# An attention-and-FFN block on eight cores: the loop's order laid anew, and the bias loads put behind the rows of maxima in SyncE's queue

## The chip, the cores and the metric

The kernel runs on one Trainium2 chip, on all 8 of its cores at once. Each core computes one batch element of 512 tokens; nothing is exchanged between cores. The metric is the device time in microseconds (us) of the slowest core, lower being better. A profiled execution gives in addition a trace of every core; the page and the rows shown here are those of core 7, the slowest.

## The reference

A block with adaptive layer norm, attention with 16 heads and a small mixture of experts, per batch element (512 x 128):

```python
mod = (_silu(L0_c) @ L0_wmod).reshape(L0_c.shape[0], 6, 1, -1)   # sa, ca, ga, sb, cb, gb
h = _layernorm(x) * (1 + ca) + sa
q, k, v = shape(h @ Wq), shape(h @ Wk), shape(h @ Wv)            # 16 heads of 64
scores = einsum('bhqd,bhkd->bhqk', q, k)
weights = softmax(scores + position_bias, axis=-1)               # bias by bucketed distance
x = x + ga * ((weights @ v) @ Wo)
h = _layernorm(x) * (1 + cb) + sb
x = x + gb * (top-1 of two experts(h) + shared expert(h))
```

The kernel reaches float32 accuracy with 16-bit matmuls: each operand is split into a high part and a low part (names in _hi and _lo), and each product is three matmuls.

## The kernel before

The 16 heads are worked off as 8 **pairs** (n = 0 to 7). Every engine has its own program, written out in the order in which it runs; engines meet only at semaphores. Pairs 1 to 6 make the loop (`for it in range(1, LAST)`, LAST is 7); pair 0 stands ahead of it and pair 7, cut into halves, behind it. The iteration of pair `it` mixes steps of several pairs:

- TensorE projects pair it+2 (`project(n, 0)`, `(n, 1)`, `(n, 2)`: query, key, value; L1299 to L1312).
- **Rough scores** (`rough_scores(n, t)`, L1370), four tiles t per pair, are a first, coarse product of queries and keys. VectorE takes the row maxima of each tile (`tops(n, t)`, L1012, one reduction over 128x1024), TensorE turns the maxima (`turn_tops`, L1409), ScalarE writes them as a row (`max_rows_out`, L765, here called MR), and SyncE copies that row by two DMAs of 1 KB into the score operand `op_b` (`max_rows_in`, L440). `max_rows_in(n)` waits for MR of pair n.
- **Scores** (`scores(it, hh, kt)`, L1388 and L1399; two heads hh, four key tiles kt) go into one of two PSUM banks. ScalarE takes the exponentials, those outside the diagonal band straight to SBUF (L733), the band in place in PSUM (L735). VectorE then multiplies the band by the exponential of the position bias (`band(it, hh, kt)`, L1022). A score tile waits until the band two tiles earlier has left its bank, so `scores(it, 0, 2)` waits for `band(it, 0, 0)`.
- The factors of that product, `exp_bias`, 308 KB per pair, are loaded by one DMA per pair, `biases_in(n)` (L409), on SyncE's queue. `band(n, 0, 0)` is the one that waits for it (semaphore `bias_in`).
- GpSimd forms the low parts of the probabilities (L584), TensorE multiplies by the values (`attend`, L1432 to L1434), VectorE normalises (`scaled_context`, L1062, L1069), and TensorE turns the result and multiplies it by Wo (`turn_context` L1498, `out_product` L1504).

SyncE's queue holds nearly all DMAs of the loop: per iteration the biases of the next pair, weights (`load_pair`, and the FFN blocks of L511), the rows of maxima, and `spread` (six DMAs of 128 KB that lay a projected pair out as score operands, L452 to L462). SyncE issues them one after another; where one waits for a semaphore, all behind it wait.

## Time and profile before

| | |
|---|---|
| median of 3 runs | 140.82 us (140.04 to 154.92) |
| the profiled execution's own time | 141.19 us |
| span of its slowest core (core 7) | 139.4 us |
| spans of the eight cores | 137.7 to 139.4 us |
| TensorE (PE) busy | 129.7 us, 93% |
| VectorE (DVE) busy | 111.3 us, 80% |
| GpSimd (POOL) busy | 88.9 us, 64% |
| ScalarE (ACT) busy | 86.6 us, 62% |

The span runs from the first to the last instruction of a core; the 1.8 us by which the execution's own time is longer lies around it. Of the two chip halves, cores 4 to 7 are some 1 us slower than cores 0 to 3 at the same granted clock of 1.0. Busy time is an average over stages that have different limits: the loop lies between about 33 and 100 us of the span.

### The profile page before, as it was taken

The page shows a single profiled execution, that of the slowest core. Times are in us where ns is not written, and L with a number is a line of the kernel's source. Part 1 is how long each engine was busy: PE and PEld are TensorE (multiplying, and loading weights), DVE is VectorE, ACT ScalarE, POOL GpSimd, SP SyncE. Part 2 cuts the span into 40 slices and gives each one's busy share as a digit, 9 for nine tenths or more (in the row PEclk, how much of TensorE's full clock was granted, in tenths as well). Part 3 has the DMA queues.
Part 4 walks back from the last instruction along what each step waited for, and adds up shares of the span by engine and source line. Part 5 has one row for each costly group of instructions (what it writes and reads, how often), then busy time and mean ns, then how long its engine had stood idle before and what let it go on. Part 6 is the DMA issues. An engine that isn't in the chain of part 4 may idle for free.

```text
span 139.4 us, 4128 instructions; the slowest of 8 cores (137.7 to 139.4 us)
## 1 busy us (share of the span) xinstructions
PE 129.7 (93%) x1480; PEld 79.4 (57%) x1480; DVE 111.3 (80%) x256; ACT 86.6 (62%) x268; POOL 88.9 (64%) x116
## 2 busy tenths in 40 slices
PE   6998987979999999999999999999979989999990
PEld 2253342437466547356546654754748768799990
DVE  0847976997989998998998999898466478887772
ACT  4226365875766768477666865896837563677750
POOL 1416025797589869588968976997999964053110
PEclk9999999999999999999999999999999999999999
DMA  4994799977754785793692388289200000000011
GB/s 110 240 192 136 194 165 209 220 153 168 98 120 110 154 140 113 173 134 52 135 221 41 83 163 152 51 186 203 38 0 5 5 0 0 5 2 2 7 38 38
DMA packets 11925, 14.82 MB, mean 106 GB/s; under 512 B 1472, under 2 KB 8032, under 8 KB 11904
## 3 DMA queue, kind: packets, MB, share of 16 engines
q1 hardware_dynamic: 11616, 14.33, 50.5%
q10 hardware_dynamic: 288, 0.23, 0.8%
q8 instruction: 12, 0.20, 0.6%
q14 instruction: 9, 0.07, 0.2%
HBM read 7.69 MB, written 0.55 MB: 59 GB/s over the span
## 4 chain that ended last, share of the span: by engine, by line
PE 72%; DVE 10%; DMA 6%; ACT 4%; issue 3%; SPq 1%; POOL 1%; DVEq 0%; ACTq 0%; POOLq 0%
PE twin L1388 7%; PE twin L1399 7%; PE twin L1254 5%; PE twin L1432 5%; PE twin L1433 4%; PE twin L1434 4%; PE twin L1370 4%; DMA exp_bias<-bias_scratch 4%; PE twin L1504 2%; PE twin L1299 2%; PE twin L1707 2%; PE twin L1498 2%; DMA far_scratch<-far_stage 2%; PE twin L1682 2%; PE twin L1704 2%
## 5 line engine op out<-in xcount | busy, mean ns | idle before, releaser
L584 POOL TENSOR_TENSOR probs_lo<-probs 128x512 f16<-128x512 f32 x55 | 56.8, 1047 | 15.6 <-DVE probs L1022 14.1
L1012 DVE TENSOR_REDUCE row_max<-twin 128x2 f32<-128x1024 f32 x28 | 34.0, 1218 | 1.0 <-PE twin L1370 1.0
L733 ACT ACTIVATE probs<-twin 128x294 f32<-128x294 f32 (+2 forms) x84 | 22.6, 308 | 13.9 <-PE twin L1399 13.7
L1022 DVE TENSOR_TENSOR probs<-twin,exp_bias 128x218 f32<-128x218 f32 (+1 forms) x56 | 23.5, 427 | 7.0 <-ACT twin L735 5.8
L1432 PE MATMUL twin<-v_hi,probs 128*128 128x65 f16 x224 | 23.1, 194 | 0.0
L1433 PE MATMUL twin<-v_lo,probs 128*128 128x64 f16 x224 | 23.1, 193 | 0.0
L1434 PE MATMUL twin<-v_hi,probs_lo 128*128 128x65 f16 x224 | 23.0, 193 | 0.0
L1432 PEld LDWEIGHTS twin<-v_hi,probs 128*128 128x128 bf16 x224 | 20.6, 97 | 4.0 <-issue 1.8
L1388 PE MATMUL twin<-op_a 128*128 128x512 f16 x56 | 21.2, 379 | 1.7 <-DVE probs L1022 1.0
L735 ACT ACTIVATE twin<-twin 128x218 f32<-128x218 f32 (+1 forms) x56 | 22.1, 395 | 0.0
L1433 PEld LDWEIGHTS twin<-v_lo,probs 128*128 128x128 bf16 x224 | 20.5, 99 | 2.2
L1399 PE MATMUL twin<-op_b 81*128 81x512 f16 x56 | 21.3, 380 | 0.0
L1434 PEld LDWEIGHTS twin<-v_hi,probs_lo 128*128 128x128 f16 x224 | 20.5, 97 | 0.0
L740 ACT ACTIVATE parts<-twin 128x512 f16<-128x512 f32 x16 | 9.5, 598 | 8.6 <-PE twin L1301 8.1
L876 ACT ACTIVATE probs<-twin,tables 128x256 f32<-128x256 f32 x24 | 11.2, 477 | 5.3 <-PE twin L1685 5.3
L1370 PE MATMUL twin<-parts 64*128 64x512 f16 x56 | 10.9, 386 | 0.1
L1254 PE MATMUL twin<-idle 128*128 128x512 bf16 x26 | 9.6, 509 | 1.2 <-DVE idle L948 1.2
L1230 DVE TENSOR_TENSOR probs_lo<-probs 128x256 f16<-128x256 f32 x20 | 8.4, 433 | 2.5 <-ACT probs L876 2.5
L1370 PEld LDWEIGHTS twin<-parts 64*128 64x128 f16 x56 | 2.7, 92 | 12.9 <-DVE row_max L1012 7.2
L525 POOL TENSOR_TENSOR rstd<-var_eps,minus_half 128x2 f32<-128x2 f32 x4 | 3.0, 756 | 10.8 <-DVE var_eps L898 10.8
L1388 PEld LDWEIGHTS twin<-op_a 128*128 128x128 f16 x56 | 5.4, 97 | 7.1 <-issue 4.8
L532 POOL TENSOR_TENSOR w_lo<-w_raw,wqk_hi 128x256 f16<-128x256 f32 x8 | 5.4, 674 | 6.3 <-ACT wqk_hi L687 6.3
(177 smaller groups left out, 312.5 us busy)
## 6 DMA issues: line engine op xcount, KB each, us to landing
op_a<-parts SPq DMA_DIRECT2D x32, 128.0 KB, 2.5
w_raw<-in_w SPq DMA_DIRECT2D x13, 256.0 KB, 4.4
exp_bias<-bias_scratch SPq DMA_DIRECT2D x8, 308.0 KB, 5.7
op_b<-parts SPq DMA_DIRECT2D x16, 128.0 KB, 2.4
x<-in_x SPq DMA_DIRECT2D x1, 256.0 KB, 3.2
w_raw<-in_w SPq DMA_DIRECT2D x2, 128.0 KB, 5.3
op_b<-const_keyrows SPq DMA_DIRECT2D x1, 256.0 KB, 7.4
wmod<-in_wmod SPq DMA_DIRECT2D x1, 256.0 KB, 6.9
```

Of the source, the lines that this page charges most:

```text
L584: pool.tensor_tensor(probs_lo[:, o:o + S], probs[:, o:o + S], probs[:, o:o + S].bitcast(BF16)[:, 1:2 * S:2], ALU.subtract).then_inc(lo_poo ...
L733: outside = act.activation(probs[:, o + a:o + b], st_bank(kt)[:, a:b], ACT.Exp)
L735: act.activation(st_bank(kt)[:, q0:q1], st_bank(kt)[:, q0:q1], ACT.Exp).then_inc(exp_band, 1)
L1012: dve.reduce_max(row_max[:, t:t + TPB + 1:TPB], s_twin(n, t)[:, :].rearrange("p (h c) -> p h c", c=S), AXX).then_inc(top_done, 2)
L1022: dve.tensor_tensor(probs[:, o + q0:o + q1], st_bank(kt)[:, q0:q1], exp_bias[:, g2 - c0:g2 - c0 - (q1 - q0):-1], ALU.mult).then_inc(band_d ...
L1254: pe.matmul(o[:, :], idle[:, 0:P], idle[:, :], start=True, stop=True)
L1370: pe.matmul(s_bank(n, t, hh)[:, :], parts[head, q:q + P], parts[head, part(n, K_HI)], start=True, stop=True).then_inc(tops_done, 1)
L1388: pe.matmul(st_bank(kt)[:, :], keys, queries, start=True, stop=False)
L1399: pe.matmul(st_bank(kt)[:, :], keys, queries, start=False, stop=True).then_inc(scores_done, 1)
L1432: pe.matmul(pv_bank(n, hh)[:, o:o + DK + 1], p_hi, vh, start=kt == 0, stop=False)
L1433: pe.matmul(pv_bank(n, hh)[:, o:o + DK], p_hi, vl, start=False, stop=False)
L1434: mm = pe.matmul(pv_bank(n, hh)[:, o:o + DK + 1], probs_lo[:, pcol:pcol + P], vh, start=False, stop=kt == TPB - 1)
```

## The change

No instruction is added or removed on any engine; they are put in another order.

- **SyncE**: each iteration begins with `max_rows_in(it + 1)`, which waits for MR; `biases_in(it + 1)` comes behind it, then `spread`, then the weights. Before, the biases and a pair of weights came ahead of that wait.
- **TensorE**: `rough_scores(it + 1, 1)` moves from the end of the iteration before to the start of this one, so three of the four tiles (1, 2, 3) lie in the iteration ahead of their pair. `project`, `attend`, `scores` and `turn_context` change places around it. The matmul that spreads the gates (L1626) moves behind the first two score tiles of the last pair.
- **VectorE**: `tops(it + 1, 1)` stands between `scaled_context` and `band(it, 0, 0)`; one tops and one low part move behind the bands. `gate_out_weights` moves behind two bands of the last pair.
- **ScalarE**: one projection copy moves ahead of an exponential, `context_out` behind the last two. **GpSimd**: one block of FFN low parts moves one iteration ahead.

```diff
--- before.py
+++ after.py
@@ -499,13 +499,12 @@
             load_pair(4)
             for it in range(PAIRS):
                 if it < LAST:
+                    max_rows_in(it + 1)
                     biases_in(sp, it + 1)
+                if it + 2 < PAIRS:
+                    spread(it + 2)
                 if it + 5 < PAIRS:
                     load_pair(it + 5)
-                if it < LAST:
-                    max_rows_in(it + 1)
-                if it + 2 < PAIRS:
-                    spread(it + 2)
                 for k in FFN_LOADS.get(it, ()):
                     cols = slice(W1 + k * PAIR_COLS, W1 + (k + 1) * PAIR_COLS)
                     sp.dma_start(w_raw[:, cols], ins["w"][:, cols]).then_inc(ffn_in[k], 16)
@@ -620,8 +619,8 @@
                     pair_weights_lo(it + 3)
                 if it == LAST - 2:
                     ffn_weights_lo(0)
+                    ffn_weights_lo(1)
                 if it == LAST - 1:
-                    ffn_weights_lo(1)
                     ffn_weights_lo(2)
                 lower_parts(it, 1)
             ffn_weights_lo(3)
@@ -800,9 +799,10 @@
             v_hi_part(2)
             for it in range(1, LAST):
                 project = it + 2 < PAIRS
-                exponentials(it, 0, (0, 1))
+                exponentials(it, 0, (0,))
                 if project:
                     pair_hi_part(it + 2, 0)
+                exponentials(it, 0, (1,))
                 if it + 3 < PAIRS:
                     qk_weights_hi(it + 3)
                 if it == LAST - 1:
@@ -817,8 +817,8 @@
                 exponentials(it, 1, (1,))
                 if project:
                     v_hi_part(it + 2)
+                exponentials(it, 1, (2, 3))
                 context_out(it - 1)
-                exponentials(it, 1, (2, 3))
                 if it == 5:
 
                     act.wait_ge(gate_diff, 1)
@@ -1097,19 +1097,19 @@
             v_lo_part(1)
             band(0, 1, 2)
             band(0, 1, 3)
-            tops(2, 1)
             v_lo_part(2)
             for it in range(1, LAST - 1):
                 scaled_context(it - 1, 0)
                 if it == 3:
                     gates_from_mod()
+                tops(it + 1, 1)
                 band(it, 0, 0)
+                pair_lo_part(it + 2, 0)
                 band(it, 0, 1)
                 tops(it + 1, 2)
-                pair_lo_part(it + 2, 0)
                 band(it, 0, 2)
+                band(it, 0, 3)
                 tops(it + 1, 3)
-                band(it, 0, 3)
                 pair_lo_part(it + 2, 1)
                 scaled_context(it - 1, 1)
                 band(it, 1, 0)
@@ -1118,16 +1118,16 @@
                 band(it, 1, 2)
                 v_lo_part(it + 2)
                 band(it, 1, 3)
-                tops(it + 2, 1)
 
             n = LAST - 1
             scaled_context(n - 1, 0)
+            tops(LAST, 1)
             band(n, 0, 0)
             band(n, 0, 1)
             tops(LAST, 2)
             band(n, 0, 2)
+            band(n, 0, 3)
             tops(LAST, 3)
-            band(n, 0, 3)
             scaled_context(n - 1, 1)
             for kt in range(TPB):
                 band(n, 1, kt)
@@ -1196,9 +1196,10 @@
                 dve.tensor_tensor(x[:, HALVES[half]], x[:, HALVES[half]], scaled, ALU.add).then_inc(y_done, 1)
 
             scaled_context(LAST - 1, 0)
+            last_band(0, 0, 0)
+            last_band(0, 0, 1)
             gate_out_weights()
-            for kt in (0, 1, 2):
-                last_band(0, 0, kt)
+            last_band(0, 0, 2)
             last_lower_part(0, 0)
             scaled_context(LAST - 1, 1)
             for kt in (0, 1, 2):
@@ -1585,48 +1586,44 @@
             scores(0, 1, 1)
             project(1, 2)
             scores(0, 1, 2)
-            rough_scores(2, 1)
             scores(0, 1, 3)
             attend(0, 0)
             project(2, 2)
             FRONT, BACK = range(TPB // 2), range(TPB // 2, TPB)
             for it in range(1, LAST):
                 more = it + 2 < PAIRS
+                rough_scores(it + 1, 1)
                 scores(it, 0, 0)
+                if more:
+                    project(it + 2, 0)
                 scores(it, 0, 1)
                 if it >= 2:
                     out_product(it - 2)
                 rough_scores(it + 1, 2)
-                if more:
-                    project(it + 2, 0)
                 scores(it, 0, 2)
+                scores(it, 0, 3)
                 attend(it - 1, 1, FRONT)
-                scores(it, 0, 3)
                 rough_scores(it + 1, 3)
                 if more:
                     project(it + 2, 1)
+                scores(it, 1, 0)
                 attend(it - 1, 1, BACK)
-                scores(it, 1, 0)
                 turn_tops(it + 1)
                 scores(it, 1, 1)
                 if more:
+                    project(it + 2, 2)
                     rough_scores(it + 2, 0)
-                if more:
-                    project(it + 2, 2)
-                turn_context(it - 1)
                 scores(it, 1, 2)
                 attend(it, 0, FRONT)
                 scores(it, 1, 3)
-                if more:
-                    rough_scores(it + 2, 1)
+                turn_context(it - 1)
                 attend(it, 0, BACK)
 
+            last_scores(0, 0, 0)
+            last_scores(0, 0, 1)
             pe.wait_ge(diag_done, 3)
             pe.wait_ge(ctx_out, LAST - 1)
             pe.matmul(TURN[:, 0:3 * P], ones[:, :], gate_diag[:, :], start=True, stop=True).then_inc(spread_gate, 1)
-
-            last_scores(0, 0, 0)
-            last_scores(0, 0, 1)
             out_product(LAST - 2)
             last_scores(0, 0, 2)
             attend(LAST - 1, 1, FRONT)
```

SyncE, the boundary between two iterations of the loop (here into pair 3's rows of maxima; the boundaries up to pair 7 read alike). `exp_bias` is the bias load, `op_b<-max_row` the rows of maxima, `op_a` and `op_b<-parts` the spread:

```order
 L462 DMA op_b<-parts 64x1024 [waits qkv_lo]
 L462 DMA op_b<-parts 64x1024
-L511 DMA w_raw<-in_w 128x512
-L409 DMA exp_bias<-bias_scratch 128x2x308
+L419 DMA w_raw<-in_w 128x512
+L510 DMA w_raw<-in_w 128x512
 L440 DMA op_b<-max_row 1x4x128 [waits mrow_done]
 L440 DMA op_b<-max_row 1x4x128
+L409 DMA exp_bias<-bias_scratch 128x2x308
 L452 DMA op_a<-parts 64x1024 [waits qkv_hi]
```

The bias load stood ahead of the wait for MR (`mrow_done`) and now stands behind it and behind the two copies of the rows.

VectorE before, from the end of pair 3's iteration into pair 4's; `bias_in4` is the semaphore of pair 4's bias load, `row_max` the tops, `probs<-twin0,exp_bias` the bands:

```order
L1022 TENSOR_TENSOR probs<-twin0,exp_bias 128x218 [waits exp_band]
L1012 TENSOR_REDUCE row_max<-twin1 128x2 [waits tops_done]
L1062 RECIPROCAL recip<-twin2 128x4 [waits norm_done,pv_done]
L1069 TENSOR_TENSOR ctx_n<-twin2,recip 128x4x64 [waits ctxT_done,recip_done]
L1022 TENSOR_TENSOR probs<-twin0,exp_bias 128x218 [waits exp_band,bias_in4]
L1022 TENSOR_TENSOR probs<-twin0,exp_bias 128x308 [waits exp_band]
L1012 TENSOR_REDUCE row_max<-twin1 128x2 [waits tops_done]
L1034 TENSOR_TENSOR parts<-twin2,parts 128x512 [waits qkv_hi]
```

The same place after the change:

```order
L1022 TENSOR_TENSOR probs<-twin0,exp_bias 128x218 [waits exp_band]
L1062 RECIPROCAL recip<-twin2 128x4 [waits norm_done,pv_done]
L1069 TENSOR_TENSOR ctx_n<-twin2,recip 128x4x64 [waits ctxT_done,recip_done]
L1012 TENSOR_REDUCE row_max<-twin1 128x2 [waits tops_done]
L1022 TENSOR_TENSOR probs<-twin0,exp_bias 128x218 [waits exp_band,bias_in4]
L1034 TENSOR_TENSOR parts<-twin2,parts 128x512 [waits qkv_hi]
L1022 TENSOR_TENSOR probs<-twin0,exp_bias 128x308 [waits exp_band]
L1012 TENSOR_REDUCE row_max<-twin1 128x2 [waits tops_done]
```

The reduction that stood ahead of `scaled_context` now stands between it and the band that waits for the bias load; the low part of the projection stands right behind that band.

## Rows read from the trace of the kernel before

**Rows 1.** Page, part 2: granted TensorE clock in 40 slices, in tenths.

```profile
PEclk9999999999999999999999999999999999999999
```

**Rows 2.** Busy us by stretch: PE, PEld, DVE, ACT, POOL; clock, DMA share, GB/s.

```profile
69.82:81.31 11.49, 11.49 (x146) 6.69 (x145) 10.57 (x21) 8.39 (x28) 9.33 (x11) 1.00 0.59 123
```

**Rows 3.** Page, part 5: line, operation xcount | busy, mean ns | idle before.

```profile
L1012 DVE TENSOR_REDUCE row_max<-twin 128x2 f32<-128x1024 f32 x28 | 34.0, 1218 | 1.0 <-PE twin L1370 1.0
L1399 PE MATMUL twin<-op_b 81*128 81x512 f16 x56 | 21.3, 380 | 0.0
```

**Rows 4.** SyncE's own waits: us in total, times, longest.

```profile
SPq L440 <- ACT max_row L765: 30.4, 8, 5.4
```

**Rows 5.** Timeline of SyncE's queue: start us, us, line, operation, count.

```profile
28.58 1.31 SPq L440 DMA_DIRECT2D op_b<-max_row  x2
58.92 0.45 SPq L409 DMA_DIRECT2D exp_bias<-bias_scratch  x1
64.39 1.32 SPq L440 DMA_DIRECT2D op_b<-max_row  x2
65.76 1.60 SPq L452 DMA_DIRECT2D op_a<-parts  x2
75.88 1.70 SPq L440 DMA_DIRECT2D op_b<-max_row  x2
```

**Rows 6.** The bias load by tile, core 7: all eight loads.

```profile
DMA to landing us min/median/max: 5.2/5.7/7.0
```

**Rows 7.** DMA issues of 82.2 to 87.3 us: KB each, us to landing.

```profile
exp_bias<-bias_scratch SPq DMA_DIRECT2D x1, 308.0 KB, 5.2
```

**Rows 8.** DMA issues of 17.5 to 18.1 us.

```profile
exp_bias<-bias_scratch SPq DMA_DIRECT2D x1, 308.0 KB, 5.6
```

**Rows 9.** The bias load by tile, core 0: all eight loads.

```profile
DMA to landing us min/median/max: 4.6/5.5/6.8
```

**Rows 10.** Weight loads of 256 and 128 KB by tile, core 7.

```profile
DMA to landing us min/median/max: 3.0/4.4/8.0
```

**Rows 11.** Timeline of VectorE: start us, us, line, operation [idle before].

```profile
23.41 0.39 DVE L1022 TENSOR_TENSOR probs<-twin,exp_bias 128x218 f32<-128x218 f32 x1 [1.06 <-DMA exp_bias<-bias_scratch]
35.42 0.76 DVE L1022 TENSOR_TENSOR probs<-twin,exp_bias 128x218 f32<-128x218 f32 x2
46.35 0.80 DVE L1022 TENSOR_TENSOR probs<-twin,exp_bias 128x218 f32<-128x218 f32 x2
69.82 0.80 DVE L1022 TENSOR_TENSOR probs<-twin,exp_bias 128x218 f32<-128x218 f32 x2
71.74 0.69 DVE L1034 TENSOR_TENSOR parts<-twin,parts 128x512 f16<-128x512 f32 x1
92.79 0.80 DVE L1022 TENSOR_TENSOR probs<-twin,exp_bias 128x218 f32<-128x218 f32 x2
102.69 0.67 DVE L1143 TENSOR_TENSOR op_b<-twin,exp_bias 128x218 f32<-128x218 f32 x2
```

**Rows 12.** Timeline of ScalarE: MR in iterations 4 and 6.

```profile
75.60 0.25 ACT L765 ACTIVATE max_row<-twin 8x128 f16<-8x128 f32 x1
97.36 0.25 ACT L765 ACTIVATE max_row<-twin 8x128 f16<-8x128 f32 x1
```

**Rows 13.** Timeline of TensorE: score, attend and rough tiles in iteration 4, and two waits.

```profile
59.41 0.38 PE L1388 MATMUL twin<-op_a 128*128 128x512 f16 x1 [0.33 <-DVE probs L1022]
70.91 0.38 PE L1388 MATMUL twin<-op_a 128*128 128x512 f16 x1
71.34 0.19 PE L1432 MATMUL twin<-v_hi,probs 128*128 128x65 f16 x1
72.07 0.38 PE L1388 MATMUL twin<-op_a 128*128 128x512 f16 x1
72.60 0.39 PE L1370 MATMUL twin<-parts 64*128 64x512 f16 x2
103.46 0.28 PE L1456 MATMUL twin<-op_a 128*128 128x256 f16 x1 [0.78 <-DVE op_b L1143]
```

## The prediction

> **What bounds the kernel now.** I read the busy time by stretch first. Between the first bands of pairs 4 and 5, one iteration, TensorE is busy for 11.49 of 11.49 us, VectorE for 10.57, GpSimd for 9.33 and ScalarE for 8.39 [rows 2]. So in the loop TensorE bounds the kernel, VectorE is 0.9 us behind, and no order of the same instructions can make a steady iteration much shorter than 11.49 us. The granted clock is at its full level in all 40 slices [rows 1], so there is nothing to be won from the clock either. What a new order can do is take away TensorE's few waits, or make new ones.
>
> Then I read the waits of SyncE's queue, since most of what moves there are DMAs. SyncE stands 30.4 us in eight waits of up to 5.4 us before the rows of maxima, for MR on ScalarE [rows 4]. In the timeline of that queue the bias load of pair 4 is issued at 58.92 and the rows of maxima, which have to wait, at 64.39 [rows 5]: the load has a start of 5.5 us on that wait. It takes 5.2 to 7.0 us from issue to landing, 5.7 in the median of eight [rows 6], and is used by the first band of its pair, at 69.82 for pair 4 [rows 11], 10.9 us after its issue. That is how it stays hidden. Only pair 0's first band is seen to wait for it: VectorE sat idle for 1.06 us until 23.41 [rows 11]. The reader is to see in these rows that the load needs half an iteration, and that it is hidden because it stands ahead of the wait.
>
> **The load behind the wait (the term that counts).** After the change the load is issued when MR is done and both copies of the rows have gone out. From rows of now: MR starts at 75.60 [rows 12], SyncE goes on at 75.88 [rows 5], 0.28 us later; from the first copy at 64.39 to the next DMA at 65.76 are 1.37 us [rows 5]; then the landing, L. The band that waits starts with the landing. From that band to the next MR: now 69.82 to 75.60, 5.78 us [rows 11, 12]. In the new order this stretch is as long. Its way leads over the third rough tile, which now starts 2.78 us after the band (72.60 [rows 13]), and behind which projection, score tile, attend half and turn of the maxima are the same work in another order. New: the second band stands behind a low part, so both first bands and the low part take 0.3 + 0.6 + 0.4 us (steps of the timeline; 0.69 with its overlap for the low part, 0.80 for two bands [rows 11]); with 0.2 us to TensorE the fourth score tile starts 1.5 us after the band, takes 0.43 (70.91 to 71.34), the attend half 0.73 (71.34 to 72.07), and the switch to a rough tile 0.1 (72.07 + 0.43 to 72.60) [rows 13]: 2.76 us. So the loop gets a second circle, over the DMA: 5.78 + 0.28 + 1.37 + L = **7.43 us + L per iteration**. It decides from L = 4.06 us on, where it equals 11.49.
>
> L is bounded by rows. Seen for this load: 5.2 us at least on core 7 [rows 6], 4.6 at least on core 0, a core of the faster half [rows 9], 7.0 at most [rows 6]. Below that stands the smallest landing of a weight load, 3.0 us [rows 10]; it has at most 256 KB, the bias load 308. In its new place the load has no weights ahead of it, and the spread right behind it. Nearest are the load with nothing behind it, 5.2 [rows 7], and that of the head, which has pieces of a spread behind it, 5.6 [rows 8]. I take 5.4, so 12.83 us per iteration, and keep 4.6 and 7.0 as ends.
>
> The Trainium skill (DMA: Bandwidth & Descriptors, section Anatomy of one DMA) gives, for DMAs issued by GpSimd, a fixed 2.0 us plus bytes over 436 GB/s. By that the estimate for 308 KB is 2.7 us, and the circle would be 10.1 us, shorter than TensorE's work; that is rival 1. The rows of this load speak against it with twice that.
>
> **The sum**, by the first band of each pair. Pair 1: it now starts at 35.42 [rows 11]. The reduction over 128x1024 that is put ahead of it takes 1.2 us [rows 3], so it starts at 36.6. Its own load is not late yet: rows of maxima at 28.58 [rows 5], + 1.37 + 5.4 = 35.4. Pair 2: MR 5.8 us later at 42.4, + 0.28 + 1.37 + 5.4 = 49.4, now 46.35 [rows 11]: 3.1 us later. Pairs 3 to 6: four circles of 12.83, 51.3 us, so pair 6 at 100.8, now 92.79. Pair 7: with no projections in iteration 6, band to MR is 92.79 to 97.36 [rows 11, 12], 4.57 us, so 4.57 + 0.28 + 1.37 + 5.4 = 11.6 us later, 112.4; now 102.69. That is **9.7 us** later. The tail behind that band keeps its length, since what feeds it was done during the wait.
>
> **The other edits, at nothing or little.** Rows of maxima first: the matmul that would wait for them, line 1399, shows no idle time in 56 [rows 3], so sending them earlier saves nothing. The rough tile and the other moves on TensorE: the same work, and TensorE waits for VectorE anyway once the circle decides. Without that cover they shift 1.2 us once, into pair 1, as above. The weights come behind the spread: pair it+5's are first used two iterations on, at least 11.49 us later, and no weight load took more than 8.0 [rows 10]. The moved copy on ScalarE and the FFN block on GpSimd lie on engines that are idle for 3.1 and 2.2 us of an iteration [rows 2]. The gating behind two bands: the third score tile of pair 7 waited 0.78 us on VectorE [rows 13]; with the gating's product no longer ahead some 0.3 us of that could go, but the late load covers it.
>
> So 141.19 + 9.7 = 150.9 us against the profiled execution's own time, which lies 0.37 above the median of 140.82: **150.5 us**. Each 0.1 us of L counts six times, 0.6 us: L = 4.6 gives 145.7, L = 7.0 gives 160.1.
>
> **Rivals.**
> 1. *The load is short enough.* If without weights ahead of it L falls below 4.06 us, TensorE stays the bound. For it: it has the queue to itself for 0.5 us, and the page's formula. Against it: it never took below 5.2 on this core [rows 6], also with nothing behind it [rows 7]. Then only the 1.2 us ahead of pair 1's band are added: 142.4, or 142.0 on the median. Chance 0.11.
> 2. *Faster.* The load is in time and TensorE loses waits. Before three of four rough tiles TensorE loses 0.1 us behind a score tile; in the new order they follow attend halves and a projection. If the gap belongs to that pair of forms, 3 x 6 x 0.1 = 1.8 us go, with 0.33 and 0.78 from waits for bands [rows 13]: 2.9 us, 138.3, or 137.9 on the median. It decides if L stays below 4.06 minus 0.3, since the iteration is then shorter. Against it speaks the same as against rival 1. Chance 0.02.
> 3. *The spread slows the load.* Six DMAs of 128 KB are issued right behind it and share its DMA engines. If that costs as much as weights on both sides, L is 7.0 [rows 6] and the time 160. Against it: pieces of a spread behind the head's load left it at 5.6 [rows 8]. Chance 0.05.
>
> The same page (section Rules for kernel authors) advises to issue a DMA early and to wait for it late. The trace agrees: pair 4's load had 10.9 us for the 5.7 it needs, and the change takes about 7 of them away.
>
> **How the numbers follow.** The forecast, that the circle over the load paces the loop, has 0.82; its own range is 145.7 (L 4.6) to 155 (L 6.1 on average over five loads). 144 to 155 leaves out most of rival 1, rival 2 and rival 3, under 2 in 10. A measurement of this kernel tells about 2% from no change, 138.0 to 143.6. Slower by more: the forecast and rival 3, 0.87, of which 0.01 goes to small L: 0.86. Within 2%: rival 1 and that, 0.12. Faster: 0.02.
>
> **What would show it.** Right: VectorE idle 1 to 2.5 us before the first band of pairs 2 to 7 with the bias load as releaser; the load issued about 1.4 us after the first copy of the rows; first bands 12.4 to 13.5 us apart instead of 11.49; TensorE waiting about 1 us per iteration for VectorE's band. Wrong step by step: L below 4.6 in its new place; MR coming more than 1 us earlier behind the first band than 5.78; pair 1's band not 1.2 us later. All is wrong if first bands stay 11.5 us apart.

## The result and the profile after

The changed kernel takes **146.38 us** in the median of four runs (145.97 to 148.48), the kernel before 140.54 in the four beside them: a ratio of 1.042, 95% interval 1.035 to 1.049. It is slower by 4%. (Ratios and intervals, here and below, leave out executions in which one half of the chip ran slower at a lower clock; medians and ranges include them.) The forecast was 150.5, with a range of 144 to 155: the sign and, at four of six pairs, the mechanism came out; the size was 4 us too large.

The profiled execution takes 146.05 us; its slowest core is now core 3. The page's parts 1, 2 and 4, and of part 5 the rows of the bands and of the score tiles (busy us, mean ns, then idle time just before them and its releaser):

```profile
span 144.3 us, 4128 instructions; the slowest of 8 cores (138.8 to 144.3 us)
PE 129.5 (90%) x1480; PEld 81.3 (56%) x1480; DVE 112.8 (78%) x256; ACT 86.8 (60%) x268; POOL 88.8 (62%) x116
PEclk9999999999999999999999999999999999999999
...
PE 55%; DMA 14%; DVE 13%; issue 6%; ACT 6%; SPq 3%; DVEq 0%; ACTq 0%
...
L1022 DVE TENSOR_TENSOR probs<-twin,exp_bias 128x218 f32<-128x218 f32 (+1 forms) x56 | 23.6, 426 | 10.1 <-DMA exp_bias<-bias_scratch 5.5
L1389 PE MATMUL twin<-op_a 128*128 128x512 f16 x56 | 21.3, 381 | 6.8 <-DVE probs L1022 6.1
```

TensorE has the same work (129.5 us; 129.7 before) at the same full clock as in [rows 1]; the span has grown around it. VectorE is idle for 5.5 us until a bias load lands, and TensorE for 6.1 us until VectorE's bands have emptied a bank. Most of that is one wait handed on: with no late load, in run 1 below, TensorE still waits 1.9 us for bands. In the chain that ended last, DMA holds 14%.

The first bands in VectorE's timeline, which answer to [rows 11] (start us, us, instruction, idle before it):

```profile
35.26 0.38 DVE L1022 TENSOR_TENSOR probs<-twin,exp_bias 128x218 f32<-128x218 f32 x1
48.91 0.39 DVE L1022 TENSOR_TENSOR probs<-twin,exp_bias 128x218 f32<-128x218 f32 x1 [2.37 <-DMA exp_bias<-bias_scratch]
61.69 0.37 DVE L1022 TENSOR_TENSOR probs<-twin,exp_bias 128x218 f32<-128x218 f32 x1
74.67 0.39 DVE L1022 TENSOR_TENSOR probs<-twin,exp_bias 128x218 f32<-128x218 f32 x1 [1.70 <-DMA exp_bias<-bias_scratch]
86.79 0.39 DVE L1022 TENSOR_TENSOR probs<-twin,exp_bias 128x218 f32<-128x218 f32 x1 [0.83 <-DMA exp_bias<-bias_scratch]
98.67 0.77 DVE L1022 TENSOR_TENSOR probs<-twin,exp_bias 128x218 f32<-128x218 f32 x2 [0.59 <-DMA exp_bias<-bias_scratch]
```

These are pairs 1 to 6. Pairs 2, 4, 5 and 6 wait for their load; pair 3 does not, and pair 7's band, at 108.3, doesn't either. The circle of the prediction can be followed once around, from pair 3's band at 61.69 to pair 4's at 74.67. MR on ScalarE (the row that answers to [rows 12]), the copies of the rows and the bias load on SyncE (those that answer to [rows 5]), and on TensorE the score tiles that wait for the band, with the rough tiles before them:

```profile
67.37 0.25 ACT L764 ACTIVATE max_row<-twin 8x128 f16<-8x128 f32 x1
```

```profile
67.65 1.32 SPq L440 DMA_DIRECT2D op_b<-max_row  x2
69.01 0.46 SPq L409 DMA_DIRECT2D exp_bias<-bias_scratch  x1
```

```profile
73.90 0.39 PE L1371 MATMUL twin<-parts 64*128 64x512 f16 x2
75.20 0.38 PE L1389 MATMUL twin<-op_a 128*128 128x512 f16 x1 [0.91 <-DVE probs L1022]
76.18 0.38 PE L1389 MATMUL twin<-op_a 128*128 128x512 f16 x1 [0.39 <-DVE probs L1022]
```

From band to MR are 5.68 us (predicted 5.78), to SyncE 0.28, the two copies 1.36 (predicted 1.37). The load is issued at 69.01 and its band starts at 74.67, 5.66 later. TensorE loses 0.91 us for that band and another 0.39 for the second one, which now stands behind a low part.

The landing times of the load by tile on core 3, the slowest, and on core 6, the fastest of the same execution:

```profile
DMA to landing us min/median/max: 3.3/4.6/6.3
```

```profile
DMA to landing us min/median/max: 3.3/4.0/4.5
```

They answer to [rows 6] and [rows 9]. Where the load takes 4.0 us in the median (core 6), pair 7's first band comes 68.8 us after pair 1's; where it takes 4.6 and once 6.3 (core 3), 73.0 us after it. The other 1.3 us between their spans of 138.8 and 144.3 us is an earlier start of core 6.

### The profile page after: what moved, and what is told of

It is laid out like the page before. It is cut to its first block, busy times and chain, and to the rows that moved or that the text cites. A ratio compares the mean times of both kernels' runs of the same rounds, so it can differ in the third digit from the quotient of the medians.

```text
span 144.3 us, 4128 instructions; the slowest of 8 cores (138.8 to 144.3 us)
## 1 busy us (share of the span) xinstructions
PE 129.5 (90%) x1480; PEld 81.3 (56%) x1480; DVE 112.8 (78%) x256; ACT 86.8 (60%) x268; POOL 88.8 (62%) x116
## 4 chain that ended last, share of the span: by engine, by line
PE 55%; DMA 14%; DVE 13%; issue 6%; ACT 6%; SPq 3%; DVEq 0%; ACTq 0%
DMA exp_bias<-bias_scratch 14%; PE twin L1255 5%; PE twin L1389 4%; DVE probs L1022 4%; SPq L440 3%; PE twin L1433 3%; PE twin L1435 3%; PE twin L1434 3%; PE twin L1400 3%; DVE row_max L1012 3%; PE twin L1371 2%; PE twin L1704 2%; DVE parts L1034 2%; PE twin L1679 2%; ACT twin L734 2%
## 5 line engine op out<-in xcount | busy, mean ns | idle before, releaser
L583 POOL TENSOR_TENSOR probs_lo<-probs 128x512 f16<-128x512 f32 x55 | 56.0, 1040 | 20.5 <-DVE probs L1022 19.2
L732 ACT ACTIVATE probs<-twin 128x294 f32<-128x294 f32 (+2 forms) x84 | 22.7, 305 | 21.5 <-PE twin L1400 17.1
L1434 PEld LDWEIGHTS twin<-v_lo,probs 128*128 128x128 bf16 x224 | 20.5, 98 | 2.4
L1389 PEld LDWEIGHTS twin<-op_a 128*128 128x128 f16 x56 | 5.4, 96 | 17.5 <-issue 12.6
L876 ACT ACTIVATE probs<-twin,tables 128x256 f32<-128x256 f32 x24 | 11.2, 475 | 5.3 <-PE twin L1682 5.3
L1371 PE MATMUL twin<-parts 64*128 64x512 f16 x56 | 10.9, 386 | 0.8 <-DVE row_max L1012 0.6
L1255 PE MATMUL twin<-idle 128*128 128x512 bf16 x26 | 8.9, 478 | 1.2 <-DVE idle L948 1.2
L524 POOL TENSOR_TENSOR rstd<-var_eps,minus_half 128x2 f32<-128x2 f32 x4 | 2.8, 716 | 11.5 <-DVE var_eps L898 11.5
L1034 DVE TENSOR_TENSOR parts<-twin,parts 128x512 f16<-128x512 f32 x13 | 8.9, 686 | 0.3
```

Source lines behind the costliest of these rows:

```text
L583: pool.tensor_tensor(probs_lo[:, o:o + S], probs[:, o:o + S], probs[:, o:o + S].bitcast(BF16)[:, 1:2 * S:2], ALU.subtract).then_inc(lo_poo ...
L732: outside = act.activation(probs[:, o + a:o + b], st_bank(kt)[:, a:b], ACT.Exp)
L1255: pe.matmul(o[:, :], idle[:, 0:P], idle[:, :], start=True, stop=True)
L1371: pe.matmul(s_bank(n, t, hh)[:, :], parts[head, q:q + P], parts[head, part(n, K_HI)], start=True, stop=True).then_inc(tops_done, 1)
L1389: pe.matmul(st_bank(kt)[:, :], keys, queries, start=True, stop=False)
L1434: pe.matmul(pv_bank(n, hh)[:, o:o + DK], p_hi, vl, start=False, stop=False)
```

## The experiments

Theory: the bias load behind the wait for MR is late and closes a second circle; this makes the slowdown. Rival: the new order on TensorE and VectorE makes it, and the load's wait only stands where another wait would. Each result is a ratio to the kernel before, run beside it.

**1. SyncE's order as before, all else changed.**

```diff
                 if it < LAST:
+                    biases_in(sp, it + 1)
+                if it + 5 < PAIRS:
+                    load_pair(it + 5)
+                if it < LAST:
                     max_rows_in(it + 1)
-                    biases_in(sp, it + 1)
                 if it + 2 < PAIRS:
                     spread(it + 2)
-                if it + 5 < PAIRS:
-                    load_pair(it + 5)
```

> The changed kernel with SyncE's loop order put back: biases and a pair of weights ahead of the rows of maxima, all other engines in the new order. Theory (the circle over the late bias load makes the loss): the band of each pair waits for no DMA, first bands of pairs 4 and 5 are about 11.5 us apart, and what is left is the 1.2 us ahead of pair 1's band, less what the tail's gating gives: 141 to 142.5 us against 140.5 before and 146.4 after. Rival (the new order on the compute engines makes the loss: a reduction ahead of the band, ScalarE's exponential behind the attend half): it stays at 145 to 146.5.

Measured 143.48 us, ratio 1.016 (1.008 to 1.025). No first band from pair 1 on waits for a load. So the queue's order makes 2.5 of the 4.2 points, and 1.6 stay: the time is 1 us above the expected interval, and the other edits are not free. On its slowest core the first bands are 13.14, 11.22, 13.03, 11.22, 11.48, 11.53 and 9.93 us apart, before 12.01, 10.93, 12.52, 10.94, 11.49, 11.48 and 9.90: 2.3 us more up to pair 7, of which 1.13 in pair 0.

**2. The kernel before, with SyncE's new order alone.**

> The kernel before with nothing but SyncE's new loop order. Theory: the same circle, 5.78 + 0.28 + 1.37 us + landing of 4.4 to 5.6 us, so first bands 11.9 to 13.0 us apart instead of 11.49, no extra 1.2 us at pair 1: 142.5 to 146 us, with the bias load as releaser of most first bands. Rival (the loss needs the new compute order): within 0.5 us of 140.5.

Measured 143.94 us, ratio 1.019 (1.011 to 1.028). Bands wait here too; in VectorE's timeline of core 5 (granted clock 0.999), the first bands of pairs 2 and 4:

```profile
45.87 0.77 DVE L1021 TENSOR_TENSOR probs<-twin,exp_bias 128x218 f32<-128x218 f32 x2 [0.68 <-DMA exp_bias<-bias_scratch]
70.08 0.77 DVE L1021 TENSOR_TENSOR probs<-twin,exp_bias 128x218 f32<-128x218 f32 x2 [0.89 <-DMA exp_bias<-bias_scratch]
```

The two halves of the change, 1.6% and 1.9%, together explain the 4.2% within their intervals. They also act on each other: here MR follows a first band after 5.23 us (core 5, pairs 1 to 5), in the changed kernel after 5.68, so the new order on the other engines makes each turn of the circle 0.45 us longer.

**3. The load in its new place behind the rows, but for the pair after next.** It is the changed kernel; pair 1's load goes ahead of the loop.

```diff
+            biases_in(sp, 1)
             for it in range(PAIRS):
                 if it < LAST:
                     max_rows_in(it + 1)
-                    biases_in(sp, it + 1)
+                if it + 2 < PAIRS:
+                    biases_in(sp, it + 2)
```

> The changed kernel, all orders new, but the load put behind the rows of maxima is that of the pair after next (pair 1's goes out ahead of the loop): the same DMA at the same place in the queue, with one iteration more time. Theory: no band waits for it, 141 to 142.5 us, as with SyncE's old order, while the landing stays at 4.4 to 5.6 us. Rival (the DMA at this place disturbs by itself, through the spread behind it or the rows of maxima): it stays at 145 to 146.5.

Measured 143.11 us, ratio 1.016 (1.008 to 1.024). VectorE's waits for the load, and the landing by tile, on its slowest core:

```profile
DVE probs L1023 <- DMA exp_bias<-bias_scratch: 1.7, 1, 1.7
```

```profile
DMA to landing us min/median/max: 4.6/5.3/6.4
```

The one wait is pair 0's. The load has the same neighbours in the queue as in the changed kernel and lands no sooner, but it is due an iteration later, and its whole cost is gone: the ratio is that of run 1, and like run 1 the time lies above the expected interval, by 0.6 us. Run 1 put back the weights as well; here they stay behind the spread, so their delay costs nothing that can be measured. It is the load's lateness that costs, not its place, the traffic or the bytes.

**4. A larger dose: the load behind the spread as well.**

```diff
                     max_rows_in(it + 1)
-                    biases_in(sp, it + 1)
                 if it + 2 < PAIRS:
                     spread(it + 2)
+                if it < LAST:
+                    biases_in(sp, it + 1)
```

> A dose: the changed kernel with the bias load put behind the six DMAs of the spread, some 3.7 us later in the queue. Theory: the circle grows by what the issue is later, less what the landing gains or loses: 7.43 + 3.7 + 4.5 to 5.5 us = 15.6 to 16.6 us per iteration, four of them and one each at pair 2 and pair 7: 165 to 172 us. Rival (the spread behind the load is what slows it, so ahead of it it costs little): at most 150.

Measured 185.89 us, ratio 1.315: the direction, and more than expected. The page (span, clock by slices) and VectorE's waits:

```profile
span 184.3 us, 4128 instructions; the slowest of 8 cores (180.1 to 184.3 us)
PEclk9999999988996599858975999579859999999998
```

```profile
DVE probs L1023 <- DMA exp_bias<-bias_scratch: 33.4, 7, 6.6
```

By the circle with the 4.4 us that SyncE needs for the spread, first bands would be some 16.6 us apart; they are 17.1 to 20.5 (core 7: 18.9 to 19.7). Part of the excess is in the rows: where TensorE waits 5 us and more per iteration its granted clock falls in some slices to about half, and band to MR grows from 5.7 to between 6.9 and 8.0 us on core 7.

**5. As 1, and the rough tile back at the end of the iteration before**, on TensorE and on VectorE.

```diff
-                rough_scores(it + 1, 1)
                 scores(it, 0, 0)
...
                 scores(it, 1, 3)
+                if more:
+                    rough_scores(it + 2, 1)
...
-                tops(it + 1, 1)
                 band(it, 0, 0)
...
                 band(it, 1, 3)
+                tops(it + 2, 1)
```

> SyncE as before and, in addition, the rough tile it had one iteration ahead goes back there (TensorE's rough tile 1 and VectorE's reduction of it end the iteration before, as before the change); all else stays changed, the low part between the two first bands too. Theory A (the 1.6% that stay when the load is early come from the 1.2 us reduction ahead of the first band): pair 1's first band comes 12.0 us after pair 0's instead of 13.14, pair 3's 12.5 us after pair 2's instead of 13.03, and the time is 140.5 to 142, within 1% of before. Theory B (they come from the low part between the two bands, for which the fourth score tile waits 0.39 us each time): 142.5 to 143.5, and the periods of pairs 2 and 4 stay at 11.2.

Measured 141.91 us, ratio 1.009 (1.005 to 1.012). Pair 1's first band is back at 12.0 us after pair 0's and pair 3's at 12.3 after pair 2's, as theory A says, but pair 2's now comes 12.1 after pair 1's (11.2 in run 1). VectorE's timeline shows why the moved reduction cost its full length. First run 1, then run 5, each ahead of pair 1's first band:

```profile
33.51 0.69 DVE L1041 TENSOR_TENSOR v_lo<-twin,v_hi 128x512 f16<-128x512 f32 x1 [1.69 <-ACT v_hi L745]
...
34.66 1.22 DVE L1013 TENSOR_REDUCE row_max<-twin 128x2 f32<-128x1024 f32 x1
35.80 0.38 DVE L1023 TENSOR_TENSOR probs<-twin,exp_bias 128x218 f32<-128x218 f32 x1
```

```profile
32.22 1.22 DVE L1013 TENSOR_REDUCE row_max<-twin 128x2 f32<-128x1024 f32 x1
33.99 0.69 DVE L1041 TENSOR_TENSOR v_lo<-twin,v_hi 128x512 f16<-128x512 f32 x1 [0.55 <-ACT v_hi L745]
...
35.14 0.37 DVE L1023 TENSOR_TENSOR probs<-twin,exp_bias 128x218 f32<-128x218 f32 x1
```

In its old place, as in the kernel before, the reduction fills a wait for ScalarE; taken away, that wait grows from 0.55 to 1.69 us, and the reduction is done behind it. Up to pair 7's first band this gives back 0.7 of run 1's 2.3 us; 1.5 stay (80.8 us from pair 0's first band, 79.3 before the change).

**6. As 1, and VectorE's low part back behind the second band and reduction, alone.**

```diff
                 band(it, 0, 0)
-                pair_lo_part(it + 2, 0)
                 band(it, 0, 1)
                 tops(it + 1, 2)
+                pair_lo_part(it + 2, 0)
```

> SyncE as before and, in addition, VectorE's low part goes back behind the second band and the second reduction; the rough tile stays moved. Theory A (reduction ahead of the first band): 142.5 to 143.5, pair 1's first band still 13.1 us after pair 0's; only the waits of 0.39 us of the fourth score tile go, and these cost little where TensorE is late for VectorE anyway. Theory B (low part between the bands): 141 to 142, periods of pairs 2 and 4 back at 10.9.

Measured 142.62 us, ratio 1.013 (1.006 to 1.020): at the lower end of theory A's interval, outside theory B's, and not to be told from run 1. Pair 1's band is still 13.14 us after pair 0's. Pair 2's and pair 4's periods fall to 11.02 and 10.73, as theory B says, but later pairs lose it again: from pair 0's first band to pair 7's it is 81.6 us, as in run 1. The low part's place alone costs nothing.

**7. As 5, and the query's projection back as a whole** on three engines: TensorE's product, ScalarE's copy and, as in 6, VectorE's low part.

```diff
                 scores(it, 0, 0)
-                if more:
-                    project(it + 2, 0)
                 scores(it, 0, 1)
...
                 rough_scores(it + 1, 2)
+                if more:
+                    project(it + 2, 0)
...
-                exponentials(it, 0, (0,))
+                exponentials(it, 0, (0, 1))
                 if project:
                     pair_hi_part(it + 2, 0)
-                exponentials(it, 0, (1,))
```

> As the run with the rough tile put back, and with the projection of the queries put back as a whole: TensorE's product behind the second rough tile, ScalarE's copy behind two exponentials, VectorE's low part behind the second reduction. Theory A (the 0.85% left come from the projection's place: in pair 1 it waits 0.98 us for the bank that a low part of V empties, where it waited 0.22 before, and the score tile behind it 0.61 us on ScalarE): pair 2's first band comes 10.9 to 11.2 us after pair 1's instead of 12.1, and the time is 140.4 to 141.3, within 0.3% of before. Theory B (they come from the attend halves, score tiles and turn of the context that changed places): 141.5 to 142.3, pair 2's band still 11.7 us or more after pair 1's.

Measured 140.34 us, ratio 0.995 (0.991 to 0.999). In run 5 TensorE's timeline had, in pair 1:

```profile
34.74 0.39 PE L1301 MATMUL twin<-hT_hi,wqk_hi 128*128 128x512 f16 x1 [0.98 <-DVE v_lo L1041]
37.46 0.38 PE L1390 MATMUL twin<-op_a 128*128 128x512 f16 x1 [0.61 <-ACT probs L733]
```

Here the first is 0.22 us on six cores, as it was before the change (on the other two TensorE waits for the rows of maxima instead), and the second is gone; pair 2's band comes 10.8 to 11.1 us after pair 1's instead of 12.1. The projection had been moved ahead to a bank that was not yet empty; this is read from the two waits, as the run puts back all three engines together. It is the larger part, 1.5 of the 2.3 us: pair 7's first band comes 79.3 us after pair 0's, as before the change. What is left of the change here (score tiles, attend halves, the turn of the context, GpSimd's block and the end's order) costs nothing; with it the kernel is 0.5% faster than before, the only one here whose interval lies below 1, and only just.

**8. As 5, with all of VectorE's and ScalarE's loop order as before, TensorE's as changed.**

```diff
                 band(it, 0, 0)
-                pair_lo_part(it + 2, 0)
                 band(it, 0, 1)
                 tops(it + 1, 2)
+                pair_lo_part(it + 2, 0)
                 band(it, 0, 2)
-                band(it, 0, 3)
                 tops(it + 1, 3)
+                band(it, 0, 3)
...
+                context_out(it - 1)
                 exponentials(it, 1, (2, 3))
-                context_out(it - 1)
```

(and ScalarE's first exponentials as in 7)

> As the run with the rough tile put back, and with VectorE's and ScalarE's order in the loop as before the change too; left of the change are TensorE's order of projections, attend halves, context turns and score tiles in the loop, GpSimd's block, and the end. Theory A (the 0.85% left there come from the low part between the first two bands): 140.6 to 141.2, periods 12.0, 10.9, 12.5, 10.9, 11.5, 11.5, 9.6. Theory B (they come from TensorE's order): 141.5 to 142.5, pair 2's first band still about 12 us after pair 1's.

Measured 151.64 us, ratio 1.075: neither theory. TensorE waits 6.0 us for ScalarE's exponentials (0.3 before the change) and VectorE's bands 18.3 us for ScalarE (5.8 before): the engines' orders no longer match. It says nothing on theory A or B, and shows only that a move stands on several engines and has to be undone on all, as in run 7.

**9. The changed kernel, the load behind the wait but ahead of the two copies.**

```diff
-                    max_rows_in(it + 1)
+                    sp.wait_ge(mrow_done, it + 2)
                     biases_in(sp, it + 1)
+                    max_rows_in(it + 1)
```

> The changed kernel with the bias load still behind the wait for MR, but ahead of the two copies of the rows. By the circle of the prediction it comes 1.37 us earlier: 5.7 + 0.28 + L = 6.0 + L, so with loads of 4.4 to 5.6 us, 10.4 to 11.6 us, it hardly decides: 143.3 to 144.3, idle time before the first bands under 0.3 us in sum. Rival: not the lateness but the place behind the wait decides, with the spread's DMAs right behind the load: 145 to 147, bands still waiting 1 us and more.

Measured 144.42 us, ratio 1.025 (1.020 to 1.030), against 1.042: the 1.4 us bought back most of the late load's cost, as the circle says. But it is 0.1 us above the expected interval, and no first band of the loop waits for its load any more. The rest is in SyncE's and TensorE's timelines, core 4:

```profile
41.47 0.38 SPq L409 DMA_DIRECT2D exp_bias<-bias_scratch  x1
41.90 1.31 SPq L440 DMA_DIRECT2D op_b<-max_row  x2
```

```profile
46.84 0.38 PE L1401 MATMUL twin<-op_b 81*128 81x512 f16 x1 [1.20 <-DMA op_b<-max_row]
```

The rows of maxima, 1 KB each, now stand behind 308 KB and are late themselves: the score matmul that needs them waits until 46.84, 4.9 us after the first copy was issued. TensorE waits for these rows on four of the eight cores, 0.7 to 1.6 us in sum, and on no core of the kernel before or the changed one. A wait changed its owner.

**10. The kernel before with the end's order alone.**

```diff
             scaled_context(LAST - 1, 0)
+            last_band(0, 0, 0)
+            last_band(0, 0, 1)
             gate_out_weights()
-            for kt in (0, 1, 2):
-                last_band(0, 0, kt)
+            last_band(0, 0, 2)
...
+            last_scores(0, 0, 0)
+            last_scores(0, 0, 1)
             pe.wait_ge(diag_done, 3)
             pe.wait_ge(ctx_out, LAST - 1)
             pe.matmul(TURN[:, 0:3 * P], ones[:, :], gate_diag[:, :], start=True, stop=True).then_inc(spread_gate, 1)
-            last_scores(0, 0, 0)
-            last_scores(0, 0, 1)
```

> The kernel before with one part of the change alone: the gating of the output weights behind two bands of the last pair on VectorE, and the matmul that spreads the gates behind two score tiles on TensorE. Theory A: the wait of 0.78 us before the third score tile of pair 7 shortens by 0.3 to 0.6 and the stretch from pair 7's first band to the end goes from 36.7 to 36.2: 140.6 to 141.0, 0.2 to 0.5% faster. Rival: the shorter end of the changed kernel comes from a TensorE or VectorE that is ahead when pair 7 comes late, and the order alone gives nothing: the same time as before to 0.1%.

Measured 140.41 us, ratio 0.997 (0.993 to 1.002): the size that was expected, and not told from none. Theory A's way was not the one: pair 7's first band comes 9.57 instead of 9.90 us after pair 6's, and the rest to the end takes 36.9 instead of 36.7, where 36.2 was expected.

**11 and 12. Run 10 with the gates' small VectorE instructions elsewhere**: behind a band of pair 6 (in 11, with their users on ScalarE and GpSimd later), or at the end of pair 0 (in 12).

```diff
-                if it == 3:
-                    gates_from_mod()
...
             for kt in range(TPB):
                 band(n, 1, kt)
+                if kt == 0:
+                    gates_from_mod()
```

```diff
-                if it == 3:
-                    gates_from_mod()
...
             band(0, 1, 2)
+            gates_from_mod()
             band(0, 1, 3)
```

> The kernel before with the end's order of the change, and with the eight small VectorE instructions of the gates (1.04 us ahead of pair 3's first band) moved behind the first band of the second head of pair 6, where VectorE sits idle 1.8 us; their users on ScalarE and GpSimd move behind them. Theory A: VectorE's work ahead of a first band is what makes iterations longer than TensorE's work, so the iteration from pair 2 to pair 3 goes from 12.5 to 11.5, the next from 10.9 to 11.5, 0.5 us in sum, and with the end 0.9 us: 140.1 to 140.6, 0.5 to 0.8% faster. Rival: the time is made up in the next iteration anyway (10.9 us), or the late gates delay ScalarE's copies at pair 6: 140.8 to 141.8.

> The kernel before with the end's order of the change, and with the eight small VectorE instructions of the gates moved forward from pair 3 to the end of pair 0, ahead of the last band of that pair, where VectorE sits idle for 0.49 us before that band and 0.55 us before a low part after it. Theory: these two idle times take up the 1.04 us, pair 1's first band stays 12.0 us after pair 0's, the periods of pairs 2 to 6 become 10.9, 11.5, 11.5, 11.5, 11.5, the one of pair 7 stays 9.6: 0.5 us from the gates and 0.4 from the end, 139.8 to 140.2 against 140.9, 0.5 to 0.8% faster. Rival: the reduction of pair 2's rough tile and the low part after it come 0.5 to 1 us later, pair 1's first band too, and the time stays at 140.4 to 140.9.

Measured 142.24 us, ratio 1.009 (1.005 to 1.013), and 141.09 us, ratio 0.998 (0.995 to 1.001). In both the bands of pairs 2 to 6 are now 11.5 us apart and the 0.5 us at pair 3 is won; with late gates pair 7's band comes 10.93 us after pair 6's instead of 9.57, with early ones pair 1's 12.56 after pair 0's instead of 12.01. Both times it went the rival's way, with times 0.4 and 0.2 us above the rival's interval: the work fits into neither of these idle times.

## Why the prediction was right or wrong

The slowest core's span, cut at first bands (us):

| stretch | before, core 7 | predicted | after, core 3 |
|---|---|---|---|
| to pair 0's first band | 23.4 | 23.4 | 22.1 |
| pair 0 to pair 1 | 12.0 | 13.2 | 13.1 |
| pair 1 to pair 7 | 67.3 | 75.8 | 73.0 |
| pair 7 to the end | 36.7 | 36.7 | 36.0 |
| span | 139.4 | 149.1 | 144.3 |

- **The mechanism** was right at pairs 2, 4, 5 and 6, and runs 1 to 4 and 9 show it: take the load's lateness away and 2.5 of the 4.2 points go, enlarge it and the time grows with it. Band to MR (5.68 for 5.78), MR to SyncE (0.28) and the two copies (1.36 for 1.37) came out. In iteration 6, band to MR is 4.50 for 4.57.
- **The term that was mis-sized is L.** It was taken as 5.4 us, from loads with weights ahead or pieces of a spread behind them. In its new place the loads of pairs 2 to 7 on core 3 took 6.33, 4.45, 5.64, 4.39, 4.54 and 3.35 us, 4.78 in the mean. With that the prediction's own sum gives 5 x (7.43 + 4.78) + (6.22 + 4.78) = 72.05 us from pair 1 to pair 7; measured were 73.0. Of the prediction's three values for L, the lower bound of 4.6 was thus the nearest, not the one taken.
- **Pair 3 is not paced by the load**, though the sum gave it a whole circle. By its load of 4.45 us it would have come 11.9 us after pair 2; it comes after 12.78, on all eight cores alike, with no wait for the load. VectorE, with no wait, does the gates' instructions (1.6 us from 58.99 to 60.55) and then the moved reduction ahead of that band, as the rows under this list show. The 0.9 us that the mean-L sum lacks lies here. The prediction left out that these instructions stand ahead of that band, though in the trace of before pair 3's first band already came 12.5 us after pair 2's, and pair 4's 10.9 after it.
- **Pair 7** was to wait 11.6 us behind pair 6's; it waited for nothing and came after 9.59. Its load, with nothing behind it, took 3.35 us, so its circle, 9.57, was no longer than the work. On cores 4 and 5, with loads of 4.09 and 3.91, it did wait, 0.57 and 0.39 us.
- **The start and the end** were taken as unchanged. The core that became the slowest had its first band 1.3 us sooner than core 7 had before (the cores' first bands lie between 20.9 and 23.7 us in the executions shown here), and the end took 0.7 us less. The end's new order is not shown to be the reason, as alone it takes 36.9 (run 10). So of the 4.8 us by which the predicted span is too long, 2.0 lie in stretches that were taken as unchanged, and in the 2.8 of the loop two errors partly cancel by luck: L is 3.7 us too much, pair 3 0.9 too little.
- **"The other edits, at nothing or little"** failed. Pair 1's 1.2 us came out as priced (13.14 for 13.2). But without the late load's cover they cost 1.6%, 2.3 us, not 1.2 once: the rough tile's reduction lost the wait it had filled (0.7 us by run 5), and the moved projection waited for a bank (1.5 us by run 7). The cover they were given, TensorE waiting anyway, holds at pairs that wait for their load and not at pairs 1 and 3.
- **Rivals.** Rival 1 needed L below 4.06; it is so on single loads and in the mean of pairs 2 to 7 on core 6 (3.96; core 2 lies at 4.06, the others at 4.5 to 4.9). On core 6, pair 7's first band comes 81.9 us after pair 0's, 0.4 more than in run 1 with no late load and 2.7 more than before the change; the span of 138.8 is as short as before only because core 6 started earlier. So rival 1's price of 1.2 us was too low as well. Rival 2 did not happen. Rival 3 went the wrong way: with the spread behind it the load got shorter than before, not longer, and it was the spread that landed later.
- The estimate by the Trainium skill (DMA: Bandwidth & Descriptors, section Anatomy of one DMA), 2.7 us, is below every load of this size seen here; the shortest on any core was 3.1 us, in run 9. The measurement decides.

VectorE ahead of pair 3's first band in the changed kernel, core 3 (first and last of the rows before it):

```profile
58.99 0.67 DVE L937 TENSOR_SCALAR gates<-mod 128x2 f32<-128x2 f32 x1
...
60.55 1.23 DVE L1012 TENSOR_REDUCE row_max<-twin 128x2 f32<-128x1024 f32 x1
```

## What to carry to other kernels

In a queue that issues in order, a DMA's start is set by the waits ahead of it: before moving one behind a wait, follow the way from its landing round to that wait's own cause, for if it closes, each iteration pays for the whole way. If the load must stand there, issue it one round earlier, as in run 3. And an instruction that "moves at no cost" leaves a hole: look what wait it filled, on every engine that takes part in the move.

## What the runs showed of the hardware

- **A load's landing changes with its place in the queue.** The same 308 KB took 5.2 to 5.8 us in the median of a core before the change (3.9 to 6.0 in the eight runs with SyncE's order as before), 4.0 to 4.7 after it, and 3.3 to 4.3 in run 9, where it goes ahead of the rest of its iteration. The spread's DMAs into `op_a` behind it went the other way: 2.5 to 2.6 us in the median of a core before, 3.6 to 4.3 after, and 2.4 to 3.1 in run 9, where the load has a longer start on them. This fits DMAs that slow each other while both are in flight, which no run here isolates. Why the load took 4.1 to 5.3 in run 3, with the same neighbours in the queue as after the change, stays open.
- **The circle makes cores differ.** Before, spans lie within 1.7 us (137.7 to 139.4), after within 5.5 (138.8 to 144.3) at the same granted clock of 1.0. From pair 1's first band to pair 7's all eight cores need 67.3 us before and 68.8 to 73.0 after, since every late load is now in the time; the metric takes the worst.
- **Waiting can cost clock.** In run 4, three iterations of core 7 (columns as in [rows 2]):

```profile
57.90:77.60 19.70, 14.07 (x145) 7.87 (x145) 12.04 (x27) 7.90 (x26) 9.13 (x10) 0.85 0.41 81
77.60:97.10 19.50, 14.40 (x145) 8.00 (x145) 10.83 (x20) 7.90 (x26) 9.61 (x13) 0.76 0.42 84
97.10:116.10 19.00, 13.27 (x145) 7.70 (x145) 10.64 (x19) 8.09 (x26) 9.14 (x10) 0.86 0.43 76
```

About the same matmuls that keep TensorE busy for 11.5 us in [rows 2] take 13.3 to 14.4 us here, at a mean granted clock of 0.76 to 0.86, which is time at the 1.2 GHz level mixed with time at 2.4. TensorE had been idle for 5 to 6 us in each iteration. In the second of these stretches it stood idle up to 78.1 us, from 73.2 on; the granted clock was 1.00 until 77.4, 0.50 from there to 84.2, and 1.00 again behind that. After the change itself, with waits of up to 1.6 us, the clock stays full. The Trainium skill (TensorE: Matmul & The Clock Gate, Part 1) says that the clock is set by how busy the engine has recently been; the trace agrees. No run changed the clock alone, so its share in run 4's extra time is read, not tested.
